# Attention and conv block: two value projections set between the first units, one head's key copies issued by another engine, one residual load moved ahead in its queue

**Profiler page.** The page is one execution under the profiler, slowest core; times in us unless marked ns, Lnnn a source line. Parts: engine busy times, 40 slices in busy tenths (PEclk is TensorE's granted clock), DMA queues, the critical chain, the costliest instruction groups (busy, mean ns, idle before and its releaser), DMA issues.

```text
span 1348.4 us, 22304 instructions
## 1 busy us (share of the span) xinstructions
PE 1236.0 (92%) x8032; PEld 648.4 (48%) x8032; DVE 996.0 (74%) x1609; ACT 878.3 (65%) x1457; POOL 467.0 (35%) x621
## 2 busy tenths in 40 slices
PE   7988899899998999899998999989998999979888
PEld 5644544545445454444445444444545444444465
DVE  3677688857887587957888578885978578784583
ACT  2567677676776667676776767766676767756332
POOL 2001018510484016620285103840166201751261
PEclk8999999999998999999999999999999999999999
DMA  8243324033442226223440334422262234300210
GB/s 278 58 115 73 94 63 108 19 75 117 102 99 59 65 81 141 49 63 94 108 108 22 73 118 101 101 64 78 63 144 45 63 94 107 79 21 0 80 33 32
DMA packets 51181, 110.86 MB, mean 82 GB/s; under 512 B 15456, under 2 KB 15840, under 8 KB 50816
## 3 DMA queue, kind: packets, MB, share of 16 engines
q1 hardware_dynamic: 48400, 100.39, 30.7%
q0 software_dynamic: 2480, 8.78, 2.3%
q10 hardware_dynamic: 192, 0.26, 0.1%
HBM read 21.81 MB, written 8.39 MB: 22 GB/s over the span
## 4 chain that ended last, share of the span: by engine, by line
PE 52%; DVE 30%; ACT 8%; issue 5%; POOL 3%; SPq 1%; DMA 1%; ACTq 0%; DVEq 0%; POOLq 0%
DVE negmax L1097 15%; PE ps_s L677 12%; PE ps_o L705 7%; PE work L778 6%; ACT probs L958 5%; PE work L717 5%; PE work L764 4%; PE work L839 4%; PE work L729 3%; PE work L844 3%; DVE tok L1173 3%; DVE ln_st L1162 3%; PE work L820 2%; DVE lo L1142 1%; PE work L752 1%
## 5 line engine op out<-in xcount | busy, mean ns | idle before, releaser
L1097 DVE TENSOR_REDUCE negmax<-ps_s 128x1 f32<-128x1024 f32 x512 | 619.4, 1214 | 215.1 <-PE ps_s L677 206.9
L958 ACT ACTIVATE probs<-ps_s,negmax 128x1024 f32<-128x1024 f32 x512 | 570.4, 1114 | 318.0 <-DVE negmax L1097 313.4
L677 PE MATMUL ps_s<-q_st,k_st 128*128 128x512 f32 x1016 | 405.5, 482 | 44.0 <-ACT probs L958 37.5
L677 PEld LDWEIGHTS ps_s<-q_st,k_st 128*128 128x128 f32 x1016 | 163.2, 191 | 285.0 <-ACT probs L958 158.7
L1379 POOL TENSOR_TENSOR v_scaled<-v_tok,rsums 128x128 f32<-128x128 f32 x128 | 56.1, 438 | 569.3 <-DVE rsums L1103 552.9
L705 PE MATMUL ps_o<-probs,v_scaled 128*32 128x512 f32 x2048 | 249.4, 605 | 0.2 <-POOL v_scaled L1379 0.2
L717 PE MATMUL work<-xg,w_qkv 128*128 128x512 f32 x256 | 121.0, 597 | 4.4 <-ACT xg L971 4.4
L778 PE MATMUL work<-ln_ch,w_qk 128*128 128x512 f32 x236 | 113.1, 601 | 3.6 <-DVE k_ch L1281 3.6
L705 PEld LDWEIGHTS ps_o<-probs,v_scaled 128*32 128x32 f32 x2048 | 53.7, 110 | 127.5 <-issue 115.9
L1438 POOL TENSOR_TENSOR x<-x,csum 128x1024 f32<-128x1024 f32 x45 | 107.5, 2390 | 2.5
L958 ACT ACTIVATION_READ_ACCUMULATOR probs<-ps_s,negmax 128x1 f32 x512 | 99.4, 194 | 0.0
(11 more groups left out here) (169 smaller groups left out, 1456.3 us busy)
## 6 DMA issues: line engine op xcount, KB each, us to landing
q_st<-hi SPq DMA_DIRECT2D x128, 128.0 KB, 2.4
q_st<-lo SPq DMA_DIRECT2D x120, 128.0 KB, 2.4
k_st<-t SPq DMA_DIRECT2D x224, 64.0 KB, 2.0
k_st<-hi SPq DMA_DIRECT2D x128, 64.0 KB, 2.0
k_st<-lo SPq DMA_DIRECT2D x128, 64.0 KB, 2.0
x<-in_x SPq DMA_DIRECT2D x8, 1024.0 KB, 6.1
out_x<-ln_ch SPq DMA_DIRECT2D x16, 512.0 KB, 2.8
xg<-in_x POOLq DMA_DIRECT2D x7, 1024.0 KB, 8.3
```

Source lines behind the costliest of these rows:

```text
L677: mm = pe.matmul(ps_s[s % 2][:, half * HALF:half * HALF + HALF], k_st[:, h, j * P:j * P + P], q_st[g][:, h, half * HALF:half * HALF + HALF ...
L958: act.activation(probs[:, j % 2, h, :], ps_s[s % 2][:, :], ACT.Exp, bias=negmax[:, s % 4:s % 4 + 1], accum_out=sums[:, j % 2, h:h + 1]).th ...
L1097: dve.tensor_reduce(negmax[:, s % 4:s % 4 + 1], ps_s[s % 2][:, :], AX_X, ALU.max, negate=True)\
```

**Old kernel.**

| what | us |
|---|---|
| median of 3 runs | 1345.71 (1343.88 to 1350.95) |
| the profiled execution's own time | 1350.22 |
| its span | 1348.4 |
| TensorE busy | 1236.0 (92%) |
| VectorE, ScalarE busy | 996.0 (74%), 878.3 (65%) |
| maximum of a unit on VectorE (L1097), mean | 1.214 |
| exponential of a unit on ScalarE (L958), mean, and reading its sum | 1.114 and 0.194 |
| SyncE issues the first queries' copies | 21.09 to 30.73 |
| SyncE issues the late half of the first keys' copies | 30.77 to 42.24 |
| SyncE issues the last spreading, then the last residual load | 1256.77 to 1259.19, 1259.23 |

**Reference program.**

```python
xn = _group_norm(xf, gn_w, gn_b)
qkv = einsum('oc,bcl->bol', w_qkv, xn) + b_qkv
weight = softmax(einsum('bct,bcs->bts', q * scale, k * scale), axis=1)
a = einsum('bts,bcs->bct', weight, v)
x = xf + einsum('oc,bcl->bol', w_proj, a) + b_proj      # xf is the residual load
t = _to_tokens(x)
t = t + _L1_attn_ref(_ln_t(t), ...)                      # linear attention, rotary, lepe
t = t + _L1_ffn_ref(_ln_t(t), ...)                       # Haar, linear, gelu, linear, Haar back
```

**Change tried.** The projections of the first heads' values move from behind the scores of units 4 and 5 to behind those of units 1 and 2, and the other heads' from slots 5 and 7 to 3 and 5, with their VectorE readers; three short products that keep TensorE busy are added in slots 2 to 4. The four copies of the fourth head's keys are issued by SyncE, behind its eight copies of queries, and no longer by ScalarE, and the semaphore of its own goes. In the last body SyncE issues the residual load ahead of the spreading.

```diff
--- before.py
+++ after.py
@@ -55,15 +55,15 @@
 
 
 PE_FIRST = {
-    "w1": (25, 27), "pq1": (11, 12), "pv1": (5, 7), "pk1": (19, 20), "gn": (39,), "pq0": (43, 44),
+    "w1": (25, 27), "pq1": (11, 12), "pv1": (3, 5), "pk1": (19, 20), "gn": (39,), "pq0": (43, 44),
     "pk0": (49, 56), "pv0": (45, 56), "values": (6, 10, 14, 18, 22, 26, 30, 34, 38, 42, 46, 50, 54, 58, 62),
-    "warm": (5, 7, 8, 9, 13, 15, 16, 17, 21, 23, 24, 28, 29, 31, 32, 33, 35, 36, 37, 40, 41, 47, 48, 51, 52, 53, 57, 59, 60, 61),
+    "warm": (2, 3, 4, 5, 7, 8, 9, 13, 15, 16, 17, 21, 23, 24, 28, 29, 31, 32, 33, 35, 36, 37, 40, 41, 47, 48, 51, 52, 53, 57, 59, 60, 61),
 }
 ACT_FIRST = {
     "copy": (35, 36), "pq1": (12, 13), "pk1": (20, 20), "apply": (41, 42), "pq0": (43, 44), "pk0": (50, 55),
 }
 DVE_FIRST = {
-    "invert": (4, 8, 12, 16, 20, 24, 28, 32, 36, 40, 44, 48, 52, 56, 60), "w1": (27, 29), "pv1": (6, 8),
+    "invert": (4, 8, 12, 16, 20, 24, 28, 32, 36, 40, 44, 48, 52, 56, 60), "w1": (27, 29), "pv1": (4, 6),
     "pq1": (13, 14), "pk1": (21, 21), "stats": (28, 33, 34, 37), "moments": (38,), "gn": (40,), "pq0": (44, 45),
     "pk0": (51, 57), "pv0": (47, 63),
 }
@@ -151,8 +151,8 @@
     "first": ("queries1", "keys1", "late_keys0", "late_keys1", "queries0", "residual", "keys0"),
     "steady": ("late_store", "late_keys0", "queries1", "half_turn0", "keys1", "half_turn1", "late_keys1",
         "queries0", "keys0", "residual", "spread"),
-    "last": ("late_store", "late_keys0", "queries1", "half_turn0", "keys1", "half_turn1", "late_keys1",
-        "spread", "residual"),
+    "last": ("late_store", "late_keys0", "queries1", "half_turn0", "keys1", "half_turn1",
+        "late_keys1", "residual", "spread"),
     "epilogue": ("late_store", "half_turn0", "half_turn1", "store"),
 }
 
@@ -229,7 +229,7 @@
 
 
 DIRECT = HG
-VALUES_LATER = {HG - 1: ("pv0", 0), HG: ("pv0", 1)}
+VALUES_LATER = {0: ("pv0", 0), 1: ("pv0", 1)}
 
 SPLIT = [("pq0", 0), ("pq0", 1), ("pk0", 0), ("pk0", 1), ("pq1", 0), ("pq1", 1), ("pk1", 0), ("pk1", 1)]
 
@@ -364,7 +364,6 @@
         q_stacked = sem("q_stacked")
         k_stacked_a = sem("k_stacked_a")
         first_stacked = [sem(f"first_stacked{h}") for h in range(HG)]
-        first_stacked_act = sem("first_stacked_act")
         first_stacked_pool = [sem(f"first_stacked_pool{h}") for h in range(HG)]
         k_stacked_b = sem("k_stacked_b")
         v_done = sem("v_done")
@@ -595,6 +594,7 @@
 
                 stack_first_k(sp, [(h, row) for h in range(3) for row in (0, 1)], first_stacked)
                 stack_first_q(sp, (0, 1), first_stacked)
+                stack_first_k(sp, [(3, row) for row in range(4)], first_stacked)
                 stack_k(sp, 0, 0, 1)
 
             def issue(i, name):
@@ -661,10 +661,8 @@
                         direct_scores(s, j, h)
                         return
                     if j == DIRECT // HG:
-                        pe.wait_ge(first_stacked[h], (4 if h < 3 else 2) * DMA)
+                        pe.wait_ge(first_stacked[h], (4 if h < 3 else 6) * DMA)
                         pe.wait_ge(first_stacked_pool[h], (4 if h < 3 else 2) * DMA)
-                        if h == 3:
-                            pe.wait_ge(first_stacked_act, 4 * DMA)
                 elif s % PHASE == 0:
                     pe.wait_ge(q_stacked, 16 * DMA * (2 * i + g + 1) - LACK)
                     pe.wait_ge(k_stacked_a, 16 * DMA * (2 * i + g + 1) - LACK)
@@ -1068,7 +1066,6 @@
                 for tile in FIRST_TILES:
                     if tile in SPLIT:
                         high_part(-1, tile)
-                stack_first_k(act, [(3, row) for row in range(4)], [first_stacked_act] * HG)
 
             def body(kind, i, post, ahead):
                 for s in range(UNITS):
```

**Predicted.** TensorE, busy 92% of the span, and its chain with VectorE and ScalarE set the pace. 5.2 us at the start plus 0.5 from the earlier residual load took 1345.7 to 1340.0 us; range 1335.5 to 1344.5.

**Effect.** Run time stayed within half a per cent, down by 0.43%.

The median is 1341.35 us (1335.19 to 1345.92, 19 runs) against 1345.71 us before (19 runs). The ratio is 0.9957, with a 95% interval of 0.9944 to 0.9969: 5.8 us less, somewhere between 4.2 and 7.5. The profiled execution took 1343.46 us.

A forecast was written before the change was run, and what follows sets the result against it.

The forecast's parts named there:

- The sum of the start: First units: unit 11's scores at about 46.3 us against 51.52 before, so 5.2 us gained, kept from there on.
- the clock would stay up: At the start: no long TensorE idle stretch ahead of the clock's fall, so values take 1.95 us a tile, not 3.62.
- the length of the direct scores: First units: 1.5 us of TensorE for each unit's direct scores, used to carry the units to unit 4 at 31.6.
- From there to unit 11's scores: Unit 4's scores at about 31.6 us, unit 7's at 39 and unit 11's at 46.3, with stacked scores of 0.75.
- The keys on SyncE: At the start: exponential 0.95 us earlier; fourth head's keys issued to about 33.5 us, landed at 36 to 38, before unit 7.
- The residual: At the end: the earlier load gives 0.5 us, not the 3.3 us by which VectorE starts earlier, as TensorE goes on projecting.
- The total: Whole kernel: 5.2 us at the start plus 0.5 at the end, 5.7 us off 1345.7, so 1340.0 us, 0.42% less.
- The slower side: Early units: clock falls anyway, 3.6 us value tiles delay units 2 and 3, keys late; some 2 us lost, 1348 us.

The follow-up runs named there:

- the large filler: The kernel before, with eight unread short products behind the scores of unit 1 and eight behind unit 2's, no work moved: 1348.51 us, ratio 1.0004.

**Why the prediction was right, and where steps of it missed.**

A unit is the scores, the maximum and the exponential of 128 keys of one head; the first 12 units, 0 to 11, are the start that is meant here.

- **The main cause.** The kernel is faster because four tiles of values are computed earlier, in time that TensorE had spent waiting for the first exponentials, and with it the clock was down for 3.4 us at the start in place of 13.7. With this move and its three short products alone the kernel took 1343.29 us against 1347.15 (ratio 0.9981, 0.9967 to 0.9996), and the time between the first maximum and that of unit 11 fell from 29.19 to 25.23 us, as with the whole change (25.17). Two traces with the old start differ by 0.3 us in this time. With only the two tiles of the first heads moved, and no short products, it was 28.03 us: the next waits took 1.99 and 0.43 us, and the clock fell a second time. In the two traces of the whole change and of before, the distance at the last of the 512 units (4.14 us) is that at unit 11 (4.06), so nothing in between adds to the gain or wins it back, except stretches of low clock.
- **Clock or work.** They aren't two gains to be added up. With products that nobody reads behind the scores of units 1 and 2, and all real work left where it was, the clock was also down for only 3.4 us, though later (29.6 to 33.0 us), and unit 11's maximum came 28.61 us behind the first, 0.3 to 0.6 us closer than with the old start. The gain needs useful work in the gap. The reverse, the whole move under a long low clock, no run shows.
- **The sum of the start was 1.2 us too high.** The prediction had 5.2 us by unit 11 and the traces show 4.0. The first step that missed is that the clock would stay up once the gap was filled: it fell at 24.1 us anyway, so that the first tile of values took 3.68 us where 1.95 had been put in, and held up unit 2 by some 1.5 us more. The second is the length of the direct scores, put at 1.5 us for a unit. That is half of what units 0 and 1 take together, overlapped (3.07 us); units 2 and 3, now parted by a tile of values, took 2.03 us each, 1.0 us more in all. So unit 4's scores started at 34.10 and not at 31.6. From there to unit 11's scores the prediction had 14.7 us and the trace shows 13.36. That error of 1.3 us the other way hid half of the first two, so that the size of the start is right in part by luck.
- **What the forecast took for the cause of the fall.** It blamed the fall of the clock on the idle stretch, but TensorE was busy all the time from 14 to 24 us in both traces. With the residual load alone moved, the clock fell at 24.5 us and TensorE's idle stretch began at 24.7. What goes with the filled gap is when the clock came back. Whether the missing stop does that or the kind of product (128 rows in place of 32), the runs don't tell apart.
- **The keys on SyncE.** The prediction saw rightly that ScalarE's issues held back the first exponential by a microsecond. In the whole change it buys nothing at the start, since TensorE is busy with values until 27.6 us: with the values moved and the issues left on ScalarE, the exponential started as late as 26.67 and unit 11 came no later. Moved alone it brings unit 11 forward by 0.6 to 0.85 us. The copies were issued in time (29.84 to 32.33 us); unit 7's scores, the first that need them, did not wait.
- **The residual.** The prediction put 0.5 us and not the time by which VectorE starts earlier (3.3 us forecast; its wait fell from 7.54 to 4.57 us), as TensorE's own projections cover the load. Between the two first profiles the stretch from the last product with the values to the first transposes shortened by 0.69 us (9.52 to 8.83). But with the old order and a load that landed in 5.1 us instead of 5.9 it was just as short (8.83 us), and with this part alone the time was 1346.88 us, a ratio of 1.0011 (0.9996 to 1.0026). Its worth is cover against a late landing.
- **The total.** 1340.0 was forecast and 1341.35 measured; the two medians differ by 4.4 us and their ratio gives 5.8, around a forecast of 5.7. Part of that agreement is luck: 4.0 and at most 0.7 us are shown in the traces. The rest can be chance or the clock elsewhere: the mean clock of the 19 runs is 0.9881, of 31 runs of the kernel before 0.9840, and of ten with the values alone 0.9856. The shorter low clock of the start should by itself lift the mean by 0.0038 (an estimate: 10.2 us at half the clock, out of 1345). The whole change shows about that, and the values alone less than half of it; why isn't settled, and the intervals of their ratios touch.
- **The slower side.** The prediction's way to a slower kernel was a clock that falls all the same, two tiles of values at 3.6 us each, and the fourth head's keys too late for unit 7. The clock did fall, but for 3.4 us, so that one tile took 3.68 us and the other 2.05, and the copies of the keys were in time.

**What to carry to other kernels.**

Where the engine that bounds a kernel waits near the start for a chain through other engines, put work there that it has to do anyway, and go on filling until the chain has caught up: two of the four tiles gave a quarter of the gain, since the next waits were still there. Look at what the filled-in work parts: two units of scores that overlap take 3.07 us together and 2.03 each when a tile stands between them. Before counting on a higher clock, try the place with products that nobody reads; they show what the clock does apart from what the work does. A load on which an engine waits for microseconds may still cost nothing, if the engine that sets the end has its own work until then.

**What the runs showed of the hardware.**

- TensorE's clock fell without an idle stretch ahead of it. After the change TensorE was busy for all of 14 to 24 us, and the clock still went to the lower of its two levels (0.50 of full, 1.2 of 2.4 GHz) at 24.1 us; with the values alone it fell at 24.7 and with the first two tiles alone at 24.4, also with TensorE busy. The Trainium skill, "TensorE: Matmul & The Clock Gate", Part 1, describes the low level as the default that activity releases. The early return in the whole change and with the large filler agrees with it; the fall behind ten busy microseconds is not what one would read from it, and the measurement decides here.
- Before, TensorE was busy without a break from 26.66 to 32.29 us, on the direct scores with 32 rows, and for 10.23 of the 11 us from 28 to 39 us, and the clock stayed low until 38.9. After the change it spent the low stretch on one tile of values with 128 rows and no idle time, and the clock came back after 3.4 us.
- Products of 32 rows that belong to two heads overlap: four took 0.74 us where two of one head took 0.72, and the scores of two units took 3.07 us together and 2.03 us each when parted.
- The spread between runs of one kernel goes with the clock. Over the 31 runs of the kernel before (1339.37 to 1350.82 us, mean clocks of 0.980 to 0.990) a fitted line gives 0.9 us for each 0.001 of clock. The Trainium skill, same page and part, says that the number of slow matmuls varies between runs of one kernel, which these runs bear out.
- ScalarE needed 4.21 us to issue four copies of 64 KB while SyncE and GpSimd were issuing theirs, and 3.90 to 5.25 us in the other runs where it issued them.
